# Gated delta rule on one core: level identities kept in place, triangles read from PSUM, ScalarE for level two, and scaled Y ahead of the small blocks

## The chip, the core and the metric

One core of a Trainium2 chip runs the whole program. The metric is the device time in microseconds (us) of one execution. TensorE does the matrix products and writes them to PSUM (eight banks, 0 to 7), VectorE (DVE in the rows) and ScalarE (ACT) read them, GpSimd (POOL) works on SBUF and issues indirect DMAs, SyncE (SP) issues the other DMAs. Each engine takes its instructions in the order of its own program and waits on semaphores.

## The reference, cut to what matters

```
qkvz = x @ w_qkvz ; b, a = x @ w_ba            # 16 key heads, 32 value heads, d = 128
q, k, v = silu(causal_conv4(q | k | v)) ; beta = sigmoid(b) ; g = -exp(A_log) * softplus(a + dt_bias)
q, k = l2norm(q) / sqrt(128), l2norm(k)
for t in range(256):                           # per batch element and value head
    state = state * exp(g_t)
    delta = (v_t - state @ k_t) * beta_t
    state = state + outer(k_t, delta)
    o_t = state @ q_t
y = rmsnorm(o * silu(z)) * norm_w ; out = x + y @ w_out + experts(x)
# experts: top-8 of 2048 rows for each of 8 heads: dot with h, silu, weighted sum of the rows
```

Eight batch elements of 256 tokens, width 256, all in float32.

## The kernel before, in words

A first part (0 to 284 us) normalizes x, finds the experts' rows and the gates. Then come 64 passes, each of them one key head (two value heads) of one pair of batch elements, that is 8 tasks of 128 tokens by one head. Passes are pipelined in two halves. While the *back* of pass n runs, the *front* of pass n+1 runs too, and both are woven into each engine's program by hand, in `one_pass` of each engine. Nothing but this order and the semaphores sets what runs when.

The front makes, per task, a matrix A: identity plus the strictly lower triangle of scaled k·k products with decays, stored transposed as `AT`. Its inverse is needed. The diagonal blocks of 16 are inverted on DVE by `eliminate`, `lower_products`, `lower_sums`, `lower_scaled`, `lower_block` (lines 1231 to 1273), on a copy `bk` that goes through DRAM. The inverses return from DRAM as `X16` and `XT16`. The back then doubles the block size three times (LEVELS 16, 32, 64): `level_E` (line 549) multiplies A by the inverse so far, DVE's `level` (1173) takes the product out of PSUM times a mask, which leaves the identity minus the rectangles below the diagonal blocks, as E, and `level_X` (559) multiplies by E from both sides.

What follows in the back: `four(1, 0, ...)` (line 651) gives Y for the first half of the tokens (y0), DVE's `scaled_y(0)` (1300, instructions on L1305) scales it, TensorE makes the state and the outputs from it, DVE updates RV (L1375), TensorE gives Y of the second half (y1), `scaled_y(1)`, the second outputs (o1). Next, in the same order on TensorE, stand `differences` (530, L532) of the coming pass, whose exponentials ACT takes (L841). ACT then takes the silu of the experts' scores (`silu_scores`, L824), DVE mixes the rows (`expert_mix(0)`, L1222 to L1228), does the convolution's taps of k (`tap`, L1187), ACT its silu (L813), TensorE `products(0)` (L539) and `squares(0)` (L546), and then `projection(1)` (L522).

DVE's order in a pass: expert_dots(0), second_outputs, level(0), expert_mix(0), taps(0), second_gated, level(1), strict_part (the `km` of L1278, the norms, the triangles L1197 with an addition of the identity L1200), mean_square, taps(1), level(2), expert_dots(1), causal_part, expert_mix(1), four rows of eliminate, scaled_y(0), the other rows, and so on.

POOL scales the first outputs, gathers the experts' rows (L958), and makes `MT` (L987) from `kq` and `DT` in two instructions.

Of the kernel before, what the change touches and what calls it, by code (L numbers as in the profile page):

```python
# [32 lines left out]
U32 = mybir.dt.uint32  # L33
# [25 lines left out]
C_ID, C_LE, C_GT, C_SU, C_EYE, C_MS = 0, 1, 2, 3, 4, 6  # L59
NC = C_MS + len(LEVELS)  # L60


def constants():

    i = np.arange(P)
    p, j = i[:, None], i[None, :]

    def level(n):
        off = (p // (2 * n) == j // (2 * n)) & (p // n == j // n + 1)
        return np.eye(P) - off  # L70

    eye = np.broadcast_to(np.eye(BL).reshape(1, BL * BL), (P, BL * BL))
    m = [np.eye(P), p <= j, p > j, p < j, eye[:, :P], eye[:, P:]] + [level(n) for n in LEVELS]
    m = np.stack([np.asarray(a, np.float32) for a in m], 1).reshape(P, NC * P)
    tail = np.zeros((P, 16), np.float32)
    tail[:, 0:8] = np.arange(8)
    return np.ascontiguousarray(np.concatenate([m, tail], 1))


def program(nc, x, wkq, wvz, ckq, cvv, woh, wba, dtb, alog, nw, wup, bup, wdn, bdn, wq, keys, table, consts, out):  # L80
    ctx = ExitStack()
    with ctx:
# [52 lines left out]
        def diagonal(s):  # L135
# [6 lines left out]
                 "w_kq w_vz wo_in xb_in blocks_out blocks_in inv_out inv_in "  # L142
                 "diff_t exp_done kk_t ss_t v_t e_t x_t xt_t proj_t y0_t s_t o0_t ks_t y1_t o1_t "
                 "yt_t out_t silu_s sq_s rv_s x_s xt_s tap_s z_s S_s qs_s sumsq_s yT_s "
                 "km_v kq_v ssk_v s_v at_v e_v conv_v ys0_v r1_v ys1_v xg_v acc_v rms_v elim_v dot_v "
# [8 lines left out]
        class Step:  # L154
# [10 lines left out]
            def wait(self, n=None):  # L165
# [5 lines left out]
                   rv_s=8, S_s=1, qs_s=4, z_s=2, yT_s=2, dot_v=2, xg_v=4, e_v=6, conv_v=4, km_v=1, kq_v=1, ssk_v=2,  # L171
                   s_v=1, at_v=2, rms_v=1, mix_v=1, elim_v=1, ys0_v=2, ys1_v=2, r1_v=4, acc_v=2, cols_p=1, zero_p=1,
                   gn_p=1, gm_p=8, rms_p=1, y_p=8, norm_p=1, half_v=1, o1_v=1, mt_p=2, w_vz=32, xb_in=16, wo_in=16, w_kq=32,
# [64 lines left out]
        xb = sb("xb", [P, KD, N])  # L238
# [6 lines left out]
        km = sb("km", [P, 4, P])  # L245
# [25 lines left out]
        neg2 = [sb(f"neg{i}", [P, TASKS]) for i in range(2)]  # L271
        norm2 = [sb(f"norm{i}", [P, 8]) for i in range(2)]
# [7 lines left out]
        E = sb("E", [P, TASKS, P])  # L280
        Y = E
# [27 lines left out]
        def _(sp):  # L309
# [29 lines left out]
            def one_pass(f, nx, b):  # L339

                if place["u"]:
                    sp.wait_ge(sm["proj_t"], last("proj_t"))
                    sp.wait_ge(sm["conv_v"], last("conv_v"))
                    sp.wait_ge(sm["out_t"], last("out_t"))
                if f is None:
                    load_wo((b + HEADS - 1) % HEADS)
                    return
                sp.dma_start(Wvz[:, :, :], wvz[bass.ds(f % HEADS, 1), :, :, :].rearrange("a p k c -> p (a k) c")).then_inc(sm["w_vz"], 16)
                sp.dma_start(cwv[:, :, :], cvv[bass.ds(f % HEADS, 1), :, :, :].rearrange("a p k c -> p (a k) c")).then_inc(sm["w_vz"], 16)
                sp.dma_start(xb[:, :, :], xnT[:, :, bass.ds((f // HEADS) * N, N)]).then_inc(sm["xb_in"], 16)  # L350
                if b is not None:
                    load_wo((b + HEADS - 1) % HEADS)
                for g in range(2):
                    sp.wait_ge(sm["at_v"], at("at_v", g + 1))
# [54 lines left out]
        def _(pe):  # L409
# [99 lines left out]
            def one_pass(f, nx, back):  # L509
# [6 lines left out]
                def projection(u):  # L516

                    bank = (7, 6, 7, 6, 7, 6)[u]
# [4 lines left out]
                    else:  # L523
                        for t in range(2 * (u - 4), 2 * (u - 4) + 2):
                            for k in range(KD):
                                done = mm(ps[:, bank, (t % 2) * 256:(t % 2) * 256 + 256], xb[:, k, t * P:(t + 1) * P],  # L526
                                          Wvz[:, k, 2 * P:4 * P], start=k == 0, stop=k == KD - 1)
# [31 lines left out]
                def level_X(lv, g):  # L559

                    src = XT16 if lv == 0 else XT
                    if lv:
                        pe.wait_ge(sm["xt_s"], at("xt_s", 2 * (lv - 1) + g + 1))
                    pe.wait_ge(sm["e_v"], at("e_v", 2 * lv + g + 1))
# [50 lines left out]
                if front:  # L615
                    pe.wait_ge(sm["exp_done"], at("exp_done", 2))
                    products(0, 6)
                    pe.wait_ge(sm["tap_s"], at("tap_s", 2))
                    squares(0, 7)
                    pe.wait_ge(sm["km_v"], at("km_v", 1))  # L620
                    projection(1)
                if back:
# [9 lines left out]
                    pe.wait_ge(sm["e_v"], at("e_v", 5))  # L632
# [30 lines left out]
                if front:  # L663
                    pe.wait_ge(sm["xb_in"], at("xb_in", 16))
# [34 lines left out]
        def _(act):  # L699
# [91 lines left out]
            def one_pass(nx, front, back):  # L791
# [3 lines left out]
                def take(u):  # L795
# [10 lines left out]
                    bank = (7, 6, 7, 6)[u]  # L806
# [116 lines left out]
        def _(pool):  # L923
# [80 lines left out]
            pool.wait_ge(zeroed, 7)  # L1004
# [12 lines left out]
        def _(dve):  # L1017
# [149 lines left out]
            def one_pass(nx, n, st, front=True):  # L1167
# [63 lines left out]
                def eliminate(j0, j1):  # L1231

                    x, b = halves_of(xr), halves_of(bk)
                    for j in range(j0, j1):
# [9 lines left out]
                        last_row[0] = st.did(V.tensor_tensor(v, v, o, ALU.subtract))  # L1244
# [24 lines left out]
                def lower_block():  # L1269
# [173 lines left out]
```

## Time and profile before

| what | us |
|---|---|
| median of three runs | 3256.69 (3244.61 to 3265.44) |
| the profiled execution | 3258.78 |
| its span, first to last instruction | 3257.0 |
| TensorE busy, weight loads busy | 2924.3, 2401.0 |
| VectorE busy | 2986.1 |
| GpSimd busy | 2334.4 |
| ScalarE busy | 1794.8 |

The span is longer than any engine's busy time: TensorE is busy for 90% and VectorE for 92% of it. The page's chain of the work that ended last goes through VectorE for 61%, TensorE for 24% and ScalarE for 8% of the span. The mean granted TensorE clock is 0.97. The passes fill the time from about 335 us on.

### The profile page before, as it was taken

How to read it: one execution, taken by the hardware profiler on the slowest of the kernel's cores; microseconds unless marked ns; L12 is line 12 of the kernel's file. 1: busy time of each engine (PE TensorE's matmuls, PEld its weight loads, DVE VectorE, ACT ScalarE, POOL GpSimd, SP SyncE). 2: the span in 40 equal slices, each digit the busy share in tenths (PEclk: the TensorE clock that was granted, in tenths of full speed). 3: DMA queues.
4: the chain of work that ended last, by engine and by line, in shares of the span. 5: the costliest groups of instructions: out<-in, count | busy, mean ns of one | idle time of the engine just before them, and what ended most of it. 6: DMA issues, size and time to landing. Idle time of an engine off the chain costs nothing.

```text
span 3257.0 us, 56634 instructions
## 1 busy us (share of the span) xinstructions
PE 2924.3 (90%) x18444; PEld 2401.0 (74%) x18444; DVE 2986.1 (92%) x9165; ACT 1794.8 (55%) x4175; POOL 2334.4 (72%) x2522
## 2 busy tenths in 40 slices
PE   7842899999999999999999999999999999999997
PEld 4421777777777877877787777777777877778776
DVE  4997899999999999999999999999999999999996
ACT  4321555565555655565555655556565665556554
POOL 0004788877778777878788877788778887788774
PEclk9975999999999999999999999999999999999999
DMA  2002555555555555556555555545555555545553
GB/s 63 1 1 68 151 143 143 133 146 157 140 140 137 151 146 142 136 140 161 138 143 139 146 155 137 140 133 157 145 139 136 146 158 147 144 131 142 159 142 83
DMA packets 541829, 428.00 MB, mean 131 GB/s; under 512 B 247008, under 2 KB 450784, under 8 KB 541536
## 3 DMA queue, kind: packets, MB, share of 16 engines
q1 hardware_dynamic: 476000, 222.98, 25.3%
q0 software_dynamic: 65536, 201.39, 23.5%
q8 instruction: 149, 2.44, 0.3%
q14 instruction: 144, 1.18, 0.1%
HBM read 345.61 MB, written 45.09 MB: 120 GB/s over the span
## 4 chain that ended last, share of the span: by engine, by line
DVE 61%; PE 24%; ACT 8%; issue 5%; POOL 1%; DMA 1%; POOLq 1%; DVEq 0%; SPq 0%; ACTq 0%
DVE mix L1228 12%; DVE qkv L1187 9%; PE ps L584 4%; DVE xr L1244 4%; PE ps L522 4%; DVE E L1175 4%; DVE outer L1240 4%; DVE rows L1207 3%; PE ps L526 3%; DVE xg L1154 3%; PE ps L556 3%; PE ps L569 3%; PE ps L576 3%; ACT L824 2%; ACT L841 2%
## 5 line engine op out<-in xcount | busy, mean ns | idle before, releaser
L958 POOL DMA_INDIRECT rows<-table,idx_all x1024 | 1190.2, 1162 | 370.0 <-issue 275.5
L813 ACT ACTIVATE qkv<-qkv 128x512 f32<-128x512 f32 x256 | 161.2, 630 | 644.1 <-DVE qkv L1187 644.1
L576 PE MATMUL ps<-XT,E 128*128 128x128 f32 x3072 | 400.4, 277 | 0.0
L1228 DVE SCALAR_TENSOR_TENSOR mix<-rows,zc,mix 128x256 f32<-128x256 f32 x896 | 390.6, 502 | 0.5 <-ACT zc L824 0.4
L556 PEld LDWEIGHTS ps<-X,AT 128*128 128x128 f32 x3072 | 363.0, 192 | 34.9 <-DMA X<-whole 23.2
L556 PE MATMUL ps<-X,AT 128*128 128x128 f32 x3072 | 375.6, 275 | 1.8 <-DMA X<-whole 1.7
L942 POOL TENSOR_SCALAR xg<-xg,rms 128x128 f32<-128x128 f32 x520 | 368.5, 723 | 7.0
L576 PEld LDWEIGHTS ps<-XT,E 128*128 128x128 f32 x3072 | 368.8, 192 | 0.0
L950 POOL TENSOR_SCALAR gm<-cst,gn 128x128 f32<-128x128 f32 x512 | 340.7, 681 | 6.4
L808 ACT ACTIVATE raw<-ps 128x512 f32<-128x512 f32 x256 | 153.0, 598 | 319.9 <-PE ps L522 319.9
L946 POOL COPY gn<-gates 128x8 f32<-128x8 f32 x64 | 12.3, 192 | 437.2 <-SPq L330 261.8
L569 PEld LDWEIGHTS ps<-E,XT 128*128 128x128 f32 x2048 | 265.5, 196 | 70.4 <-issue 67.7
L1187 DVE SCALAR_TENSOR_TENSOR qkv<-raw,cwkq,qkv 128x510 f32<-128x510 f32 (+2 forms) x384 | 287.7, 749 | 31.9 <-ACT qkv L809 13.4
L1175 DVE TENSOR_TENSOR E<-ps,cst 128x512 f32<-128x512 f32 x384 | 257.7, 687 | 46.2 <-PE ps L556 43.2
L1187 DVE SCALAR_TENSOR_TENSOR qkv<-raw,cwv,qkv 128x510 f32<-128x510 f32 (+2 forms) x384 | 285.4, 744 | 6.8
L522 PE MATMUL ps<-xnT,Wkq 128*128 128x512 f32 x512 | 272.4, 658 | 6.2 <-DVE km L1278 0.4
L569 PE MATMUL ps<-E,XT 128*128 128x128 f32 x2048 | 274.9, 278 | 0.5 <-DMA XT<-whole 0.5
L827 ACT ACTIVATE XT<-ps 128x512 f32<-128x512 f32 x384 | 228.1, 594 | 79.5 <-PE ps L576 73.6
L505 PE MATMUL ps<-wo,yT 128*128 128x256 f32 x1040 | 248.2, 382 | 0.0
L1207 DVE CUSTOM_DVE_ANT_0 rows<-rows,h_all 128x128 f32<-128x128 f32 x1024 | 240.0, 298 | 8.5 <-SPq L330 8.5
L522 PE MATMUL ps<-xnT,Wvz 128*128 128x512 f32 x512 | 242.5, 596 | 0.0
L526 PE MATMUL ps<-Wvz,xb 128*128 128x256 f32 x1024 | 241.9, 379 | 0.0
(165 smaller groups left out, 6352.8 us busy)
## 6 DMA issues: line engine op xcount, KB each, us to landing
Wvz<-wvz SPq DMA_DIRECT2D x64, 512.0 KB, 3.2
xb<-xnT SPq DMA_DIRECT2D x64, 512.0 KB, 4.5
whole<-AT SPq DMA_DIRECT2D x128, 256.0 KB
X<-whole SPq DMA_DIRECT2D x128, 256.0 KB, 4.4
XT<-whole SPq DMA_DIRECT2D x128, 256.0 KB, 4.8
wo<-woh SPq DMA_DIRECT2D x65, 256.0 KB, 4.5
Wkq<-wkq SPq DMA_DIRECT2D x64, 256.0 KB, 2.9
rows<-table,idx_all POOLq DMA_INDIRECT x1024
```

What stands on the lines that cost most here:

```text
L522: done = mm(ps[:, bank, :], w[:, k, :], xnT[:, k, bass.ds(pn * N, N)], start=k == 0, stop=k == KD - 1)
L526: done = mm(ps[:, bank, (t % 2) * 256:(t % 2) * 256 + 256], xb[:, k, t * P:(t + 1) * P], Wvz[:, k, 2 * P:4 * P], start=k == 0, stop=k == K ...
L556: done = mm(ps[:, g, (a % 4) * P:(a % 4 + 1) * P], AT_b[:, a, :], src[:, a, :], start=True, stop=True)
L569: done = mm(ps[:, 2 + g, (a % 4) * P:(a % 4 + 1) * P], src[:, a, :], E[:, a, :], start=True, stop=True)
L576: done = mm(ps[:, 4 + g, (a % 4) * P:(a % 4 + 1) * P], E[:, a, :], src[:, a, :], start=True, stop=True)
L942: pool.tensor_scalar(xg[:, a, :], xg[:, a, :], rms[:, a:a + 1], None, ALU.mult).then_inc(sm["y_p"], 1)
L950: pool.tensor_scalar(gm[:, a, :], mask(C_LE), gn[:, a:a + 1], None, ALU.mult).then_inc(sm["gm_p"], 1)
L958: pool.indirect_dma_start(rows[:, m, :], None, table[:, :], bass.IndirectOffsetOnAxis(ap=idx_all[:, f // 4, c:c + 1], axis=0)).then_inc(ga ...
L1175: V.tensor_tensor(E[:, 4 * g:4 * g + 4, :], ps[:, g, :].rearrange("p (a i) -> p a i", a=4), mask(C_MS + lv, 4), ALU.mult)\
L1187: ins = V.scalar_tensor_tensor(out=o, in0=i, scalar=w, in1=o, op0=ALU.mult, op1=ALU.add)
L1207: st.did(V.tensor_tensor_reduce(out=rows[:, k, 0:P], in0=rows[:, k, 0:P], in1=h2_all[:, n // 4, :], scale=1.0, scalar=0.0, op0=ALU.mult, o ...
L1228: sums[s] = st.did(V.scalar_tensor_tensor(out=mix[:, s, :], in0=rows[:, m, P:ROW], scalar=zc[:, 1, m:m + 1], in1=mix[:, s, :], op0=ALU.mul ...
```

## The change

It has these parts:

- Three buffers, one for each level, hold identities from the start. DVE writes only the rectangles into them: level 0 by a predicated copy with the mask `C_OFF`, level 2 by one copy of 64 rows by 4 x 64 elements. The rectangles of level 1 are written by ACT, in four copies of 32 rows by 4 x 32 elements, in `second_level`, and TensorE waits for them through `e_s`.
- `AT` holds the negated products and no identity and no mask. `km` is gone, and the triangles read k·k from PSUM bank 6. `nscol` is a new small column, and `scol` is made from it.
- `projection(1)` goes to bank 7 rather than 6, and waits for `ssk_v`; `squares(1)` waits for the triangles.
- DVE does `scaled_y(0)` in front of all of `eliminate`. `Y` is kept in `X` rather than `E`.
- `xb`, a copy of the pass's part of `xnT`, and its DMA are gone; `projection(4)` and `(5)` read `xnT`.

```diff
-        E = sb("E", [P, TASKS, P])
-        Y = E
+        Es = [sb(f"E{lv}", [P, TASKS, P]) for lv in range(len(LEVELS))]
+        Y = X
...
-                sp.dma_start(xb[:, :, :], xnT[:, :, bass.ds((f // HEADS) * N, N)]).then_inc(sm["xb_in"], 16)
...
-                    bank = (7, 6, 7, 6, 7, 6)[u]
+                    bank = (7, 7, 7, 6, 7, 6)[u]
...
-                    pe.wait_ge(sm["km_v"], at("km_v", 1))
+                    pe.wait_ge(sm["ssk_v"], at("ssk_v", 1))
                     projection(1)
...
-                    pe.wait_ge(sm["ssk_v"], at("ssk_v", 1))
+                    pe.wait_ge(sm["tap_s"], at("tap_s", 4))
                     products(1, 7)
-                    pe.wait_ge(sm["tap_s"], at("tap_s", 4))
+                    pe.wait_ge(sm["at_v"], at("at_v", 8))
                     squares(1, 6)
...
+                def second_level(g):
+                    act.wait_ge(sm["e_t"], at("e_t", 3 + g))
+                    for p0, c0 in ((32, 0), (96, 64)):
+                        A(Es[1][p0:p0 + 32, 4 * g:4 * g + 4, c0:c0 + 32],
+                          ps[p0:p0 + 32, g, :].rearrange("p (a i) -> p a i", a=4)[:, :, c0:c0 + 32], ACT.Copy).then_inc(sm["e_s"], 1)
...
                     take_XT(0, 1)
+                    second_level(0)
+                    second_level(1)
                     act.wait_ge(sm["xg_v"], at("xg_v", 2))
                     squares(1)
...
+            for buf in Es:
+                pool.tensor_copy(buf[:, :, :], mask(C_ID, TASKS)).then_inc(zeroed, 1)
...
-                    V.tensor_tensor(E[:, 4 * g:4 * g + 4, :], ps[:, g, :].rearrange("p (a i) -> p a i", a=4), mask(C_MS + lv, 4), ALU.mult)\
-                        .then_inc(sm["e_v"], 1)
+                    e, new = Es[lv][:, 4 * g:4 * g + 4, :], ps[:, g, :].rearrange("p (a i) -> p a i", a=4)
+                    if lv == 0:
+                        done = V.copy_predicated(e, mask(C_OFF, 4).bitcast(U32), new)
+                    else:
+                        done = V.tensor_copy(e[64:128, :, 0:64], new[64:128, :, 0:64])
+                    done.then_inc(sm["e_v"], 1)
...
-                        st.did(V.scalar_tensor_tensor(out=AT[:, a, :], in0=km[:, a // R, :], scalar=scol[:, a:a + 1], in1=DT[:, a, :],
-                                                      op0=ALU.mult, op1=ALU.mult))
-                    st.wait()
-                    V.tensor_tensor(AT[:, 4 * g:4 * g + 4, :], AT[:, 4 * g:4 * g + 4, :], mask(C_ID, 4), ALU.add).then_inc(sm["at_v"], 1)
+                        V.scalar_tensor_tensor(out=AT[:, a, :], in0=ps[:, 6, (a // R) * P:(a // R + 1) * P], scalar=nscol[:, a:a + 1], in1=DT[:, a, :],
+                                               op0=ALU.mult, op1=ALU.mult).then_inc(sm["at_v"], 1)
...
-                    V.tensor_tensor(km[:, :, :], ps[:, 6, :].rearrange("p (t i) -> p t i", t=4), mask(C_SU, 4), ALU.mult).then_inc(sm["km_v"], 1)
...
-                    level(1, 0)
-                    level(1, 1)
...
+                if back:
+                    scaled_y(0, 1, "y0_t", "ys0_v")
                 if front:
                     dve.wait_ge(sm["blocks_in"], at("blocks_in", 16))
                     dve.wait_ge(sm["zero_p"], at("zero_p", 1))
-                    eliminate(0, 4)
-                if back:
-                    scaled_y(0, 1, "y0_t", "ys0_v")
-                if front:
-                    eliminate(4, HB - 1)
+                    eliminate(0, HB - 1)
                     lower_products()
```

## Rows read from the trace of the kernel before

**Rows 1.** Busy time by stretch: ten passes, then projection(1) to y0 of one pass.
```profile
1534.00:1990.90 456.90, 428.17 (x2783) 359.91 (x2782) 430.61 (x1211) 267.23 (x632) 363.63 (x391) 0.99 0.54 143
...
1672.23:1686.84 14.61, 14.61 (x108) 12.70 (x109) 14.25 (x49) 9.50 (x23) 13.27 (x15) 1.00 0.52 140
```
**Rows 2.** L1278 over the whole run, then VectorE's timeline: where passes begin.
```profile
L1278 DVE TENSOR_TENSOR km<-ps,cst x64: 691/692/693, 300.4 to 3172.1; 128x512 f32<-128x512 f32 x64
...
1581.16 0.69 DVE L1278 TENSOR_TENSOR km<-ps,cst 128x512 f32<-128x512 f32 x1
1626.74 0.69 DVE L1278 TENSOR_TENSOR km<-ps,cst 128x512 f32<-128x512 f32 x1
1671.48 0.69 DVE L1278 TENSOR_TENSOR km<-ps,cst 128x512 f32<-128x512 f32 x1
...
3035.80 0.69 DVE L1278 TENSOR_TENSOR km<-ps,cst 128x512 f32<-128x512 f32 x1
...
3082.91 0.69 DVE L1278 TENSOR_TENSOR km<-ps,cst 128x512 f32<-128x512 f32 x1
```
**Rows 3.** TensorE's waits, whole run: us in total, times, longest us.
```profile
PE ps L584 <- DVE RV L1375: 54.7, 36, 1.6
PE ps L584 <- DVE E L1305: 52.9, 29, 2.1
```
**Rows 4.** Groups by line, VectorE, ten passes: busy us, mean ns, idle before.
```profile
L1200 DVE TENSOR_TENSOR AT<-AT,cst 128x512 f32<-128x512 f32 x20 | 14.1, 703 | 0.7
```
**Rows 5.** TensorE's timeline in a short pass: start us, duration us.
```profile
1671.18 0.95 PE L546 MATMUL ps<-ones,sq 128*128 128x1 f32 x8
1672.23 1.98 PE L522 MATMUL ps<-xnT,Wkq 128*128 128x512 f32 x4
...
1685.79 1.05 PE L584 MATMUL ps<-RV,XT 128*128 128x128 f32 x8
...
1716.96 1.98 PE L522 MATMUL ps<-xnT,Wkq 128*128 128x512 f32 x4
```
**Rows 6.** VectorE's timeline in the same pass.
```profile
1678.88 1.42 DVE L1175 TENSOR_TENSOR E<-ps,cst 128x512 f32<-128x512 f32 x2
...
1686.70 0.21 DVE L1240 TENSOR_TENSOR outer<-bk,xr 64x14 f32<-64x14 f32 x1
...
1688.33 0.74 DVE L1305 TENSOR_TENSOR E<-ps,scol 128x256 f32<-128x256 f32 x2
1688.99 0.63 DVE L1240 TENSOR_TENSOR outer<-bk,xr 64x30 f32<-64x30 f32 x1
1689.66 1.20 DVE L1244 TENSOR_TENSOR xr<-xr,outer 64x30 f32<-64x30 f32 x1
1690.89 0.18 DVE L1240 TENSOR_TENSOR outer<-bk,xr 64x24 f32<-64x24 f32 x1
...
1698.47 1.12 DVE L1375 SCALAR_TENSOR_TENSOR RV<-ps,neg,RV 128x128 f32<-128x128 f32 x4
...
1706.07 0.69 DVE L1175 TENSOR_TENSOR E<-ps,cst 128x512 f32<-128x512 f32 x1
...
1708.29 0.49 DVE L1222 SCALAR_TENSOR_TENSOR mix<-rows,zc,acc 128x256 f32<-128x256 f32 x1 [0.64 <-ACT zc L824]
```
**Rows 7.** VectorE's timeline in a middle pass.
```profile
1597.02 1.28 DVE L1240 TENSOR_TENSOR outer<-bk,xr 64x24 f32<-64x24 f32 x1
1598.33 1.19 DVE L1244 TENSOR_TENSOR xr<-xr,outer 64x24 f32<-64x24 f32 x1
```
**Rows 8.** POOL's timeline: MT in the middle and in the short pass.
```profile
1596.99 2.50 POOL L987 TENSOR_TENSOR MT<-kq,DT 128x512 f32<-128x512 f32 x2
...
1688.30 2.51 POOL L987 TENSOR_TENSOR MT<-kq,DT 128x512 f32<-128x512 f32 x2
```
**Rows 9.** ScalarE and TensorE's timelines: take(1), and a long pass's projection(1).
```profile
1718.98 0.60 ACT L808 ACTIVATE raw<-ps 128x512 f32<-128x512 f32 x1 [1.87 <-PE ps L522]
...
3036.55 3.33 PE L522 MATMUL ps<-xnT,Wkq 128*128 128x512 f32 x4
```

More of the change, by code:

```diff
@@ L57 @@
 LEVELS = [16, 32, 64]
-C_ID, C_LE, C_GT, C_SU, C_EYE, C_MS = 0, 1, 2, 3, 4, 6
-NC = C_MS + len(LEVELS)
+C_ID, C_LE, C_GT, C_EYE, C_OFF = 0, 1, 2, 3, 5
+NC = 6
 def constants():
@@ L66, in constants @@
     p, j = i[:, None], i[None, :]
-    def level(n):
-        off = (p // (2 * n) == j // (2 * n)) & (p // n == j // n + 1)
-        return np.eye(P) - off
+    off = (p // (2 * BL) == j // (2 * BL)) & (p // BL == j // BL + 1)
     eye = np.broadcast_to(np.eye(BL).reshape(1, BL * BL), (P, BL * BL))
-    m = [np.eye(P), p <= j, p > j, p < j, eye[:, :P], eye[:, P:]] + [level(n) for n in LEVELS]
+    m = [np.eye(P), p <= j, p > j, eye[:, :P], eye[:, P:], off]
     m = np.stack([np.asarray(a, np.float32) for a in m], 1).reshape(P, NC * P)
@@ L141, in program @@
                  "tr_t tr_s step_v sc_v exp_s "
-                 "w_kq w_vz wo_in xb_in blocks_out blocks_in inv_out inv_in "
+                 "w_kq w_vz wo_in blocks_out blocks_in inv_out inv_in "
                  "diff_t exp_done kk_t ss_t v_t e_t x_t xt_t proj_t y0_t s_t o0_t ks_t y1_t o1_t "
-                 "yt_t out_t silu_s sq_s rv_s x_s xt_s tap_s z_s S_s qs_s sumsq_s yT_s "
-                 "km_v kq_v ssk_v s_v at_v e_v conv_v ys0_v r1_v ys1_v xg_v acc_v rms_v elim_v dot_v "
+                 "yt_t out_t silu_s sq_s e_s rv_s x_s xt_s tap_s z_s S_s qs_s sumsq_s yT_s "
+                 "kq_v ssk_v s_v at_v e_v conv_v ys0_v r1_v ys1_v xg_v acc_v rms_v elim_v dot_v "
                  "gn_p gm_p cols_p norm_p mt_p rms_p y_p zero_p scal_step silu_e sim_v mix_v "
@@ L170, in program @@
                    y1_t=1, o1_t=1, out_t=2, silu_e=2, exp_done=2, tap_s=8, x_s=4, xt_s=6, silu_s=4, sq_s=2, sumsq_s=8,
-                   rv_s=8, S_s=1, qs_s=4, z_s=2, yT_s=2, dot_v=2, xg_v=4, e_v=6, conv_v=4, km_v=1, kq_v=1, ssk_v=2,
-                   s_v=1, at_v=2, rms_v=1, mix_v=1, elim_v=1, ys0_v=2, ys1_v=2, r1_v=4, acc_v=2, cols_p=1, zero_p=1,
-                   gn_p=1, gm_p=8, rms_p=1, y_p=8, norm_p=1, half_v=1, o1_v=1, mt_p=2, w_vz=32, xb_in=16, wo_in=16, w_kq=32,
+                   rv_s=8, S_s=1, qs_s=4, z_s=2, yT_s=2, dot_v=2, xg_v=4, e_v=4, e_s=4, conv_v=4, kq_v=1, ssk_v=2,
+                   s_v=1, at_v=8, rms_v=1, mix_v=1, elim_v=1, ys0_v=2, ys1_v=2, r1_v=4, acc_v=2, cols_p=1, zero_p=1,
+                   gn_p=1, gm_p=8, rms_p=1, y_p=8, norm_p=1, half_v=1, o1_v=1, mt_p=2, w_vz=32, wo_in=16, w_kq=32,
                    blocks_out=32, blocks_in=16, inv_out=16, inv_in=32, invt_out=16, invt_in=32)
@@ L271, in program @@
         neg2 = [sb(f"neg{i}", [P, TASKS]) for i in range(2)]
+        nscol = sb("nscol", [P, TASKS])
         norm2 = [sb(f"norm{i}", [P, 8]) for i in range(2)]
@@ L353, in one_pass @@
                 for g in range(2):
-                    sp.wait_ge(sm["at_v"], at("at_v", g + 1))
+                    sp.wait_ge(sm["at_v"], at("at_v", 4 * g + 4))
                     sp.dma_start(matrices(0, g), AT2[nx][:, 4 * g:4 * g + 4, :]).then_inc(sm["blocks_out"], 16)
@@ L525, in projection @@
                             for k in range(KD):
-                                done = mm(ps[:, bank, (t % 2) * 256:(t % 2) * 256 + 256], xb[:, k, t * P:(t + 1) * P],
+                                done = mm(ps[:, bank, (t % 2) * 256:(t % 2) * 256 + 256], xnT[:, k, pn * N + t * P:pn * N + (t + 1) * P],
                                           Wvz[:, k, 2 * P:4 * P], start=k == 0, stop=k == KD - 1)
@@ L559, in level_X @@
                 def level_X(lv, g):
-                    src = XT16 if lv == 0 else XT
+                    src, E = XT16 if lv == 0 else XT, Es[lv]
                     if lv:
                         pe.wait_ge(sm["xt_s"], at("xt_s", 2 * (lv - 1) + g + 1))
-                    pe.wait_ge(sm["e_v"], at("e_v", 2 * lv + g + 1))
+                    if lv == 1:
+                        pe.wait_ge(sm["e_s"], at("e_s", 2 * g + 2))
+                    else:
+                        pe.wait_ge(sm["e_v"], at("e_v", lv + g + 1))
                     if lv == 0 and place["u"]:
@@ L631, in one_pass @@
                             done.then_inc(sm["v_t"], 1)
-                    pe.wait_ge(sm["e_v"], at("e_v", 5))
+                    pe.wait_ge(sm["e_v"], at("e_v", 3))
                     for b in range(2):
@@ L805, in take @@
                         act.wait_ge(sm["conv_v"], last("conv_v", u + 3))
-                    bank = (7, 6, 7, 6)[u]
+                    bank = (7, 7, 7, 6)[u]
                     w = cwkq[:, u, 3:4] if u < 2 else cwv[:, u - 2, 3:4]
@@ L1003, in _ @@
             pool.memset(norm2[1][:, :], 0.0).then_inc(zeroed, 1)
-            pool.wait_ge(zeroed, 7)
+            for buf in Es:
+                pool.tensor_copy(buf[:, :, :], mask(C_ID, TASKS)).then_inc(zeroed, 1)
+            pool.wait_ge(zeroed, 10)
             one_pass(0, 0, None)
@@ L1174, in level @@
                     dve.wait_ge(sm["e_t"], at("e_t", 2 * lv + g + 1))
-                    V.tensor_tensor(E[:, 4 * g:4 * g + 4, :], ps[:, g, :].rearrange("p (a i) -> p a i", a=4), mask(C_MS + lv, 4), ALU.mult)\
-                        .then_inc(sm["e_v"], 1)
+                    e, new = Es[lv][:, 4 * g:4 * g + 4, :], ps[:, g, :].rearrange("p (a i) -> p a i", a=4)
+                    if lv == 0:
+                        done = V.copy_predicated(e, mask(C_OFF, 4).bitcast(U32), new)
+                    else:
+                        done = V.tensor_copy(e[64:128, :, 0:64], new[64:128, :, 0:64])
+                    done.then_inc(sm["e_v"], 1)
                 def tap(u, d):
@@ L1243, in eliminate @@
                         v = x[:, :, j + 1:HB, 0:m]
-                        last_row[0] = st.did(V.tensor_tensor(v, v, o, ALU.subtract))
+                        last_row[0] = st.did(V.tensor_tensor(v, v, o, ALU.add))
                 def lower_products():
@@ L1272, in lower_block @@
                     st.wait(last_row[0])
-                    last_row[0] = st.did(V.tensor_reduce(x[:, HB:BL, 0:HB], prod[:, :, :, :], AX_X, ALU.add, negate=True))
+                    last_row[0] = st.did(V.tensor_reduce(x[:, HB:BL, 0:HB], prod[:, :, :, :], AX_X, ALU.add))
                 def strict_part():
                     dve.wait_ge(sm["kk_t"], at("kk_t", 1))
-                    V.tensor_tensor(km[:, :, :], ps[:, 6, :].rearrange("p (t i) -> p t i", t=4), mask(C_SU, 4), ALU.mult).then_inc(sm["km_v"], 1)
                     dve.wait_ge(sm["ss_t"], at("ss_t", 1))
@@ L1285, in strict_part @@
                     st.wait()
-                    V.tensor_tensor(scol[:, :].rearrange("p (t r) -> p t r", t=4), cols[:, 0, :].rearrange("p (t r) -> p t r", t=4),
-                                    rk2[:, :].unsqueeze(2).broadcast_to([P, 4, R]), ALU.mult).then_inc(sm["s_v"], 1)
+                    V.scalar_tensor_tensor(out=nscol[:, :].rearrange("p (t r) -> p t r", t=4), in0=cols[:, 0, :].rearrange("p (t r) -> p t r", t=4),
+                                           scalar=-1.0, in1=rk2[:, :].unsqueeze(2).broadcast_to([P, 4, R]), op0=ALU.mult, op1=ALU.mult)\
+                        .then_inc(sm["s_v"], 1)
                     dve.wait_ge(sm["s_v"], at("s_v", 1))
-                    dve.wait_ge(sm["km_v"], at("km_v", 1))
+                    st.did(V.tensor_scalar(scol[:, :], nscol[:, :], -1.0, None, ALU.mult))
                     triangle(0)
```

4 lines of the change are left out of this document (removed).

## The prediction

> **What bounds the kernel now.** I read the busy times by stretch, then where each pass begins, then the waits, and last the timelines of one pass. In ten passes of 456.9 us VectorE is busy for 430.6 and TensorE for 428.2 us: two engines are nearly full, and neither is always so [rows 1]. A pass takes 45.6 us on the mean (2871.7 us for 63 steps). In the timelines the 62 passes after the first come in three lengths: 36 short ones of 44.74 us, like 1626.74 to 1671.48, 9 middle ones of 45.58, like 1581.16 to 1626.74, and 17 long ones of 47.1, like 3035.80 to 3082.91 [rows 2]. In a long pass four matmuls of projection(1) take 3.33 us where a short one has 1.98: the granted clock is there at its lower level, 1.2 GHz [rows 5, 9].
>
> What sets the length is a ring, and only what lies on it counts. I follow it in the short pass. From the start of projection(1) at 1672.23 TensorE runs without a gap through the levels to the end of y0 at 1686.84: 14.61 busy us in 14.61 [rows 1, 5]. VectorE takes level 2's product about when it is ready (1678.88 to 1680.30), then dots, mixes, eliminates, and ends RV at 1699.59 [rows 6]. TensorE waits for RV 36 times by 1.5 us, and 29 times for the scaled Y by 1.8 us [rows 3]. From RV the ring goes over y1, the differences, ACT's exponentials and scores, mix(0), taps of k, ACT's silu, products and squares, to the next projection(1) at 1716.96 [rows 5]. So the ring is 27.36 us from projection(1) to RV and 17.37 us back.
>
> **The change part by part.** Short pass first.
>
> *VectorE's savings before the levels.* km goes (0.69), both identity additions (2 x 0.70), both copies of level 1 (2 x 0.69): 3.5 us less a small column of about 0.2 [rows 2, 4, 6]. They lie between taps(0) and taps(1). There the ring runs on TensorE: squares end at 1672.13, km at 1672.17, and projection(1) begins at 1672.23 [rows 2, 5]. What VectorE gains turns into waiting for level 2's product. Worth on the ring: 0. If TensorE's run were not gapless, it would be worth more; that is a rival.
>
> *The new wait in front of projection(1).* It waits no longer for km, which ran beside the squares, but for a small VectorE instruction that can start only after them. Squares' end to projection(1) was 0.10; now a wake-up of about 0.04, 0.16 for the instruction, 0.06 for the other wake-up (km's end to projection(1)): 0.25. Queued behind on TensorE are all the levels, so this is +0.15 on the ring.
>
> *Level 2's copy.* The second of the two, with a quarter of the elements in half of the rows, should take about 0.35 rather than 0.69 (the nearest row is half of L1305's pair, 0.37) [rows 6]. VectorE would reach the end of mix(1) 0.34 us sooner, at 14.13 after projection(1) (it was 1686.70, thus 14.47), if nothing blocks it.
>
> *Scaled Y in front.* Now VectorE stands at y0, which TensorE delivers at 14.61. It waits about 0.5 us, and behind it wait all of elimination, the products, RV. Scaled Y runs from 14.65 to 15.39. The wait of TensorE for it (1.8 us in middle and long passes) goes. But TensorE was not the ring there: it arrives later at y1 in any case, and waits there. What is late next is RV, as in the short pass.
>
> *From scaled Y to RV.* Before: from 1689.07 to 1699.59, 10.52 us. Four row pairs that were in front now come behind: 1686.70 to 1688.33, +1.63. In the 10.52 two instructions took 0.63 and 1.20 where their like take 0.18: 1.47 us lost. They run while POOL makes MT (1688.30, 2.51 us) [rows 6, 8]. In a middle pass MT is 1 us earlier in the pass, and two instructions lose 1.28 + 1.19 - 0.36 = 2.11 us [rows 7, 8]. That is the whole difference of 0.8 us between middle and short. Scaled Y itself, whose input is in PSUM, runs beside MT unharmed (1688.33 to 1689.07).
> The Trainium skill (SBUF — State Buffer, Who interferes with whom) says that a VectorE instruction with two SBUF inputs and a GpSimd instruction that reads SBUF exclude each other, and that one with a single SBUF input is not concerned; the trace agrees, 1.20 against 0.18 and 0.74 unharmed. By this rule the position of MT against scaled Y decides the loss, which is a rival below.
> I place MT by the middle pass (1597.02 less 1581.16 + 0.75, 15.1 after projection(1)), since the additions that slowed the gathers in short passes are gone. Less 0.15 for the ring's delay and up to 0.4 for an earlier start in VectorE's wait it is 14.5 to 15. Then the loss is 1.35; bounds 1.1 (MT wholly beside wait and scaled Y but for its second half) and 2.2 (MT right behind).
> Sum to RV: 14.65 + 0.74 + 10.52 + 1.63 - 1.47 + 1.35 = 27.42. Ring: 27.42 + 17.37 + 0.15 = 44.94, that is +0.20 on 44.74.
>
> *Middle passes* become like it: -0.64. *Long passes:* TensorE comes 1.5 us later to y0, VectorE is ahead of it by less, MT falls into the mixing; from the shorter copy and the lost wait I take -0.3, between +0.2 and -0.8.
>
> *ACT's four copies.* Nearest price 0.3 each, ACT's 128x128 copies in its timeline start 0.3 apart: 1.2 us. They delay the squares' sums and take(1); ACT idles 1.87 us before take(1), which covers them [rows 9]. If that cover is gone, taps(1) come later, and VectorE has over 1.5 us there. 0.
>
> *Level 0 by predicated copy.* No row shows one. It runs at 1706.07 and again behind it, and mix(0) starts at 1708.29 by ACT's scores, after 0.64 of idling [rows 6]. The nearest row, L1175 with the same operands, has 0.69. Lower bound 0.35: nothing gained. Upper bound twice, 1.38: 1706.07 + 2.76 is 1708.83, +0.5 per pass. Taken at 0.69: 0.
>
> *xb and the rest.* One 512 KB DMA per pass goes; no wait of TensorE in these passes names xb, 0 (bounds -0.1 and 0). AT leaves sooner, but the small blocks wait for VectorE. The buffers of identities cost POOL three copies once, beside others' work: 0 to 5 us.
>
> Sum: 36 x 0.20 - 9 x 0.64 - 17 x 0.3 = 7.2 - 5.8 - 5.1 = -3.7 us on the profiled 3258.8 (span 3257.0), 2.1 above the median of the runs. Against the median: 3253.
>
> **Rivals.**
> *Freed VectorE time counts (faster).* For it: VectorE has 61% of the chain and 92% of the span. It would give up 3.5 + 0.7 us per pass; TensorE's gaps of 2.9 us (28.7 in ten passes) cap that [rows 1]. 62 x 2.9 = 180: 3075. Against it: the gapless 14.61. Chance 0.10.
> *Fewer long passes, or MT falls better (faster).* If 17 long passes become 45.2 each, 17 x 1.9 = 32, and a loss of 1.1 gives 15 more: 3205. Chance 0.18.
> *MT right behind scaled Y (slower).* POOL reaches MT as late as in short passes, at 15.4 or later: the loss is 2.2 instead of 1.35, in every pass. 62 x 0.85 = 53: 3306. It decides when MT comes after 15.1. Or the predicated copy costs twice, 62 x 0.5 = 31 more. Chance 0.16 together.
> *More long passes (slower).* The half clock comes just behind TensorE's idling before products, which wait for ACT's silu, and the new wait adds 0.15 us of idling behind it. 17 more at 2.2 us: +37, 3290. The Trainium skill (TensorE: Matmul & The Clock Gate, Part 1) says that the clock is cut when the engine was little busy shortly before; by it the new wait can only add such passes. Chance 0.06.
> *The forecast, no change.* Chance 0.50.
>
> **How the numbers follow.** A measurement tells about 1% (33 us) from nothing. Forecast 3253, own range 3225 to 3285. The range goes to 3185, leaving out the first rival, and to 3310, taking in the slower ones. Faster by over 1%: 0.10 + 0.18 + a little of the forecast's edge, 0.30. Slower: 0.16 + 0.06 less a part that stays within 1%, 0.20. Same: 0.50.
>
> **What would show it.** After: L1278, L1200 gone, VectorE's busy time down by about 4 us a pass; VectorE waiting for TensorE at level 2's copies and at L1305 by 0.5 us; no wait of TensorE for scaled Y, but 1.4 us for RV in nearly every pass; projection(1) 0.25 us behind the squares; short passes of 44.9. Wrong would be: TensorE without a wait at RV, or passes under 44.

## The result and the profile after

The changed kernel takes 3319.88 us (median of ten runs, 3317.44 to 3326.73) against 3262.55 of the kernel before: ratio 1.0181, interval 1.016 to 1.0203. It is slower by 57 us, and above my range. The profiled execution took 3317.22 us, 58.4 more than the one before. In the stretch of rows 1 (456.9 us, ten passes before and 9.8 now) VectorE's busy time is 387.0 us rather than 430.6, and TensorE's 424.3 rather than 428.2. Over the whole run VectorE is busy for 2763.3 us, 222.8 less than before, which is 3.5 us a pass; TensorE is busy for 2954.1 us, 29.8 more, in part because more of its work runs at the lower clock. Both engines now idle for a larger share of the time, and the kernel takes longer. Busy time by stretch, with the columns of rows 1 (TensorE, its weight loads, VectorE, ScalarE, GpSimd, then the granted clock):
```profile
1587.00:1596.00 9.00, 8.71 (x44) 7.04 (x45) 7.22 (x27) 6.05 (x18) 3.31 (x7) 0.81 0.79 186
...
1534.00:1990.90 456.90, 424.28 (x2738) 359.43 (x2737) 387.01 (x1150) 274.36 (x663) 353.38 (x385) 0.98 0.50 131
```
The waits of TensorE, answering [rows 3]:
```profile
PE ps L581 <- DVE RV L1379: 123.0, 63, 2.0
...
PE ps L516 <- DVE ss L1287: 23.0, 64, 0.7
```
The wait for RV comes now in all 63 passes with a back half (36 before) and is 1.96 us rather than 1.5. The wait for scaled Y (29 times before) is gone but for one of 0.5 us. In front of projection(1) a new one of 0.35 us stands in every pass.

VectorE's timeline in one pass at full clock, answering [rows 6]. projection(1) begins at 1513.99:
```profile
1502.84 0.74 DVE L1183 COPY_PREDICATED E<-cst,ps 128x512 f32<-128x512 uint32 x1 [1.69 <-PE ps L550]
...
1505.07 0.49 DVE L1230 SCALAR_TENSOR_TENSOR mix<-rows,zc,acc 128x256 f32<-128x256 f32 x1 [0.60 <-ACT zc L826]
...
1513.78 0.16 DVE L1287 TENSOR_SCALAR ss<-ps 128x4 f32<-128x4 f32 x1 [2.07 <-PE ps L540]
...
1521.37 0.43 DVE L1185 COPY E<-ps 64x256 f32<-64x256 f32 x1 [0.47 <-PE ps L550]
...
1528.65 0.76 DVE L1313 TENSOR_TENSOR X<-ps,scol 128x256 f32<-128x256 f32 x2
1529.32 0.79 DVE L1248 TENSOR_TENSOR outer<-bk,xr 64x14 f32<-64x14 f32 x1
1530.15 1.20 DVE L1252 TENSOR_TENSOR xr<-xr,outer 64x14 f32<-64x14 f32 x1
1531.38 0.17 DVE L1248 TENSOR_TENSOR outer<-bk,xr 64x24 f32<-64x24 f32 x1
...
1540.69 1.12 DVE L1379 SCALAR_TENSOR_TENSOR RV<-ps,neg,RV 128x128 f32<-128x128 f32 x4
```
VectorE's freed time is there as waits: 2.07 us for the squares, 0.47 for level 2. Scaled Y starts 14.66 us after projection(1), as soon as y0 is there. The first two instructions of the elimination lose 0.79 + 1.20 - 0.36 = 1.63 us beside POOL's MT:
```profile
1528.80 2.51 POOL L991 TENSOR_TENSOR MT<-kq,DT 128x512 f32<-128x512 f32 x2
```
TensorE's timeline in this pass and in a long one, answering [rows 5, 9]:
```profile
1512.69 0.95 PE L540 MATMUL ps<-ones,sq 128*128 128x1 f32 x8
1513.99 1.98 PE L516 MATMUL ps<-xnT,Wkq 128*128 128x512 f32 x4 [0.35 <-DVE ss L1287]
...
1527.56 1.05 PE L581 MATMUL ps<-RV,XT 128*128 128x128 f32 x8
...
1541.86 1.16 PE L581 MATMUL ps<-RV,XT 128*128 128x128 f32 x8 [1.96 <-DVE RV L1379]
1542.86 1.89 PE L520 MATMUL ps<-Wvz,xnT 128*128 128x256 f32 x8
...
1587.29 1.16 PE L581 MATMUL ps<-RV,XT 128*128 128x128 f32 x8 [1.95 <-DVE RV L1379]
1588.28 3.54 PE L520 MATMUL ps<-Wvz,xnT 128*128 128x256 f32 x8
```
Behind the wait for RV the eight matmuls of projection(5) take 1.89 us in one pass and 3.54 in the next: the granted clock is 0.81 on the mean of 1587 to 1596, so part of it ran at 1.2 GHz. Counted in the timelines, of 62 passes 24 take 45.2 to 45.5 us, 37 take 47.1 or more (two of these 47.5 and 48.7), and one 46.1. Before it was 36 of 44.74, 9 of 45.6, 17 of 47.1. In all 37 the clock falls just behind the wait for RV and costs 1.67 us (the scores' mix starts 10.38 us after RV's end instead of 8.71). In the kernel before, 16 of the 17 falls lay behind the wait for ACT's silu, at projection(1), and one behind a wait of 2.1 us for scaled Y.

### The profile page after: what moved, and what is told of

Same layout as the page of the kernel before. It is cut to its first block, busy times and chain, and to the rows that moved or that the text cites. A ratio compares the mean times of both kernels' runs of the same rounds, so it can differ in the third digit from the quotient of the medians.

```text
span 3315.3 us, 56446 instructions
## 1 busy us (share of the span) xinstructions
PE 2954.1 (89%) x18444; PEld 2441.3 (74%) x18444; DVE 2763.3 (83%) x8909; ACT 1868.5 (56%) x4431; POOL 2319.7 (70%) x2525
## 4 chain that ended last, share of the span: by engine, by line
PE 44%; DVE 41%; ACT 9%; issue 4%; POOL 1%; POOLq 1%; DVEq 0%; DMA 0%; ACTq 0%; SPq 0%
DVE qkv L1197 8%; PE ps L573 7%; PE ps L516 7%; PE ps L581 6%; DVE mix L1236 5%; PE ps L520 5%; DVE xr L1252 4%; PE ps L533 4%; PE ps L550 4%; PE ps L566 4%; DVE outer L1248 3%; PE ps L540 3%; ACT L826 2%; ACT L843 2%; ACT DT L843 2%
## 5 line engine op out<-in xcount | busy, mean ns | idle before, releaser
L962 POOL DMA_INDIRECT rows<-table,idx_all x1024 | 1170.4, 1143 | 367.2 <-issue 281.4
L520 PE MATMUL ps<-Wvz,xnT 128*128 128x256 f32 x1024 | 297.0, 443 | 0.0
L516 PE MATMUL ps<-xnT,Wkq 128*128 128x512 f32 x512 | 250.8, 613 | 23.0 <-DVE ss L1287 23.0
L581 PEld LDWEIGHTS ps<-RV,XT 128*128 128x128 f32 x1024 | 133.3, 197 | 180.0 <-DVE RV L1379 148.3
L581 PE MATMUL ps<-RV,XT 128*128 128x128 f32 x1024 | 147.9, 290 | 124.4 <-DVE RV L1379 123.0
L520 PEld LDWEIGHTS ps<-Wvz,xnT 128*128 128x128 f32 x1024 | 226.3, 227 | 37.2 <-issue 0.7
```

The lines of the kernel that those rows point to most:

```text
L516: done = mm(ps[:, bank, :], w[:, k, :], xnT[:, k, bass.ds(pn * N, N)], start=k == 0, stop=k == KD - 1)
L520: done = mm(ps[:, bank, (t % 2) * 256:(t % 2) * 256 + 256], xnT[:, k, pn * N + t * P:pn * N + (t + 1) * P], Wvz[:, k, 2 * P:4 * P], start= ...
L581: done = mm(ps[:, bank, o:o + P], lhs(b, r, a), rhs[:, a, :], start=True, stop=True)
L962: pool.indirect_dma_start(rows[:, m, :], None, table[:, :], bass.IndirectOffsetOnAxis(ap=idx_all[:, f // 4, c:c + 1], axis=0)).then_inc(ga ...
```

## The experiments

The ratios compare each kernel with the runs of the kernel before on its own chip; the profiles of two kernels can come from different chips. A "fall" is the granted clock going from 2.4 to 1.2 GHz, and "long" is a pass lengthened by one. The counts are from the profiled execution of each kernel, for the 62 passes after the first.

**One part undone: the order of scaled Y.**
```diff
-                if back:
-                    scaled_y(0, 1, "y0_t", "ys0_v")
                 if front:
...
-                    eliminate(0, HB - 1)
+                    eliminate(0, 4)
+                if back:
+                    scaled_y(0, 1, "y0_t", "ys0_v")
+                if front:
+                    eliminate(4, HB - 1)
```


> The changed kernel with one part undone: scaled Y of the first half stands again behind four rows of the elimination. Theory (ring and half clock): the ring is as long, since VectorE reaches the elimination at about 14.4 us after projection(1) and y0 is there at 14.6; MT now falls into the rows in front of scaled Y, loses 2.1 rather than 1.6 us, and TensorE waits about 1.5 to 2 us for scaled Y in place of the 1.96 us for RV. Passes at full clock 45.6 to 45.9 us. The long passes (47.1 us, 37 of them in the changed kernel) come from the wait for RV, just ahead of proj(5) and the differences; with that wait under 0.5 us the stretches at half clock there go, perhaps to 10 to 20 of another kind: 3270 to 3290 us. Rival (the order costs by itself, VectorE standing at y0): 3255 to 3265 us and a shorter ring. Rival (the order has nothing to do with it): 3320 us.

Measured: 3303.13 us, ratio 1.0105 (1.0074 to 1.0137). 40 passes take 45.59 us and RV ends at 27.95 us after projection(1): the ring is no shorter, as expected. TensorE's wait, for scaled Y, stands in front of the state's products (1.73 us in these passes, 1.52 in the long pass shown); the next wait, for RV, is gone:
```profile
1529.96 1.16 PE L581 MATMUL ps<-X,Kd 128*128 128x128 f32 x8 [1.52 <-DVE X L1313]
1530.96 1.06 PE L581 MATMUL ps<-X,MT 128*128 128x128 f32 x8
...
1539.03 1.16 PE L581 MATMUL ps<-RV,XT 128*128 128x128 f32 x8
```
There are 18 falls, all of them at projection(1), behind the wait for ACT's silu. I had 3270 to 3290; the time is higher because the falls are at the upper end of my count, and because TensorE waits nine times, 9.4 us in all, for the DMA of the inverses. The rest of the change, without the new order, costs 1% all the same. MT's place explains part of it: at 14.8 us it meets two instructions of the rows in front of scaled Y, which take 1.29 and 1.19 us, a loss of 2.1 us instead of 1.47.

**One part alone: the new order in the kernel before.** The same edit in the other direction.

> The kernel before with one part of the change alone: scaled Y of the first half in front of all rows of the elimination. Theory (the order is what moves TensorE's wait to RV and keeps it there in every pass): scaled Y at 14.65 us after projection(1), RV ends at 27.5 to 28 us, no wait of TensorE for scaled Y, a wait for RV of 1.6 to 2 us in every pass, and long passes through half clock in 20 to 40 of 62: 3285 to 3315 us. Rival (the order is harmless, the new wait in front of projection(1), AT read from PSUM or the predicated copy cost the time): 3240 to 3265 us.

Measured: 3337.90 us, ratio 1.020 (1.0156 to 1.0244), more than the whole change. VectorE's timeline, projection(1) at 1524.9:
```profile
1539.59 0.75 DVE L1305 TENSOR_TENSOR E<-ps,scol 128x256 f32<-128x256 f32 x2
...
1541.08 1.25 DVE L1240 TENSOR_TENSOR outer<-bk,xr 64x30 f32<-64x30 f32 x1
1542.37 1.19 DVE L1244 TENSOR_TENSOR xr<-xr,outer 64x30 f32<-64x30 f32 x1
```
```profile
1541.01 2.50 POOL L987 TENSOR_TENSOR MT<-kq,DT 128x512 f32<-128x512 f32 x2
```
Scaled Y is at 14.65, MT at 16.08 as in the short passes of before, and now it meets only instructions that read two tiles in SBUF ("two-input"): 2.08 us lost. Before, four rows were done by then and scaled Y ran beside MT unharmed [rows 6, 8]. RV ends at 28.25, the wait for it is 2.4 us, 43 of 62 passes are long. The order alone makes the kernel slower; the run before this one shows that the rest does so too. The two do not add up (2.0% and 1.05% against 1.8%), since the rest moves MT to 14.8, where it costs the new order less (1.63) and the old order more (2.1).

**Filling TensorE's wait for RV.** Two matmuls whose result is overwritten run where TensorE would idle.
```diff
                     finish_out(1)
+                    for _ in range(2):
+                        mm(ps[:, 0, :], ident, qkv_b[:, KCH, :], start=True, stop=True)
                     pe.wait_ge(sm["r1_v"], at("r1_v", 4))
```


> The changed kernel, with two added float32 matmuls of 128x512 into PSUM bank 0 ahead of TensorE's wait for RV (their result is overwritten by y1, nothing is left out). They take 1.73 us and lie in the wait of 1.96 us. Theory (the wait for RV is what lets the clock fall, and 37 long passes are 1.67 us longer for it): nearly all passes 45.45 us, 3258 us, 3255 to 3275; the wait for RV reads 0.2 to 0.3 us. Rival (the ring alone is longer and the clock falls for another reason, such as the smaller wait in front of projection(1) or the load from xnT): no change, 3315 to 3325 us, with as many long passes.

Measured: 3326.81 us, ratio 1.0158 (1.0112 to 1.0204): no gain. Yet no pass is slow behind RV any more (8.70 to 8.93 us from RV to the mix in all 62). 37 passes are long at another place, behind the waits for ACT's silu and for the norms:
```profile
1611.02 1.13 PE L533 MATMUL ps<-qkv 128*128 128x128 f32 x8 [0.96 <-ACT qkv L811]
1611.99 0.95 PE L540 MATMUL ps<-ones,sq 128*128 128x1 f32 x8
1613.29 3.37 PE L516 MATMUL ps<-xnT,Wkq 128*128 128x512 f32 x4 [0.36 <-DVE ss L1289]
```
My theory named one idle stretch as the cause and was wrong in that: where one is closed, the fall comes at the next. So a rival was open again: the number of falls could be fixed whatever TensorE does.

**Filling both waits.** The two matmuls as above and, ahead of products:
```diff
                     pe.wait_ge(sm["exp_done"], at("exp_done", 2))
+                    if back:
+                        mm(ps[:, 6, :], ident, qkv_b[:, KCH, :], start=True, stop=True)
                     products(0, 6)
```


> The changed kernel with added float32 matmuls of 128x512 in both of TensorE's waits: two in the one for RV, into bank 0, and one ahead of products(0), into bank 6, where the wait for ACT's silu is 0.95 us. All results are overwritten, nothing is left out. With RV's wait alone filled the stretches at half clock only moved to projection(1). Theory (each idle stretch of TensorE can let the clock fall, and with both filled none is left): all passes 45.45 us, none long, 3250 to 3265 us. Rival (the number of falls is fixed and has nothing to do with idling): 3315 to 3335 us, long passes as many as before, elsewhere.

Measured: 3257.41 us, ratio 0.9984 (0.9955 to 1.0013). 57 passes of 45.40 us, 4 of 45.19, one of 46.14, none long. The waits, as above:
```profile
PE ps L516 <- DVE ss L1291: 23.0, 64, 0.7
...
PE ps L581 <- DVE RV L1383: 14.9, 60, 0.3
...
PE ps L533 <- ACT qkv L813: 9.1, 2, 4.7
```
No fall of the clock is left in these passes, so their number is not fixed. Three matmuls more per pass make the changed kernel faster by 62 us. All of it is clock, since the passes without a fall are as long as before (45.40 and 45.45 us). Behind what is left of the waits, 0.35 and 0.25 us, no fall comes; so the new wait in front of projection(1) causes none by itself.

**The same in the kernel before.** First the one matmul ahead of products, then also one ahead of the wait for scaled Y (`mm(ps[:, 0, :], ident, qkv_b[:, KCH, :], ...)`). (The first of the two expectations puts all 17 falls behind the wait for ACT's silu; it is 16.)

> The kernel before, with one added float32 matmul of 128x512 into bank 6 ahead of products(0), in the wait of 0.95 us for ACT's silu; its result is overwritten. In the kernel before all 17 long passes fall to half clock just behind this wait. Theory: they go, 17 x 2.37 = 40 us less, 3215 to 3235 us, if the waits for RV (1.52 us) and for scaled Y (1.98 us) don't let the clock fall in their turn. Rival (the number of falls is fixed): they appear behind RV or scaled Y, each costing 1.7 us, 3245 to 3270 us.

> The kernel before with one added matmul of 128x512 ahead of products(0) and one ahead of TensorE's wait for scaled Y. With products alone filled, 9 falls were left, all in passes where TensorE waits 2 us for scaled Y. Theory: they go too; all passes 44.7 to 45.6 us, the ring of the kernel before without the clock: 3215 to 3235 us, against 3257 us of the changed kernel so filled: the ring of the change is longer by 0.4 to 0.6 us. Rival: the added matmul lengthens short passes, where TensorE does not wait for scaled Y: 3250 us or more.

Measured: 3243.40 us, ratio 0.9941 (0.9919 to 0.9963), and 3238.26 us, ratio 0.9909 (0.9878 to 0.9939). With the first, the falls at projection(1) are gone, and 9 passes are long behind the wait for scaled Y, where the state's eight matmuls read 1.88 us:
```profile
416.28 1.88 PE L584 MATMUL ps<-E,Kd 128*128 128x128 f32 x8 [2.04 <-DVE E L1307]
```
With the second no fall is left; one pass of 62 is over 46.3 us. The first result lies between the two theories; the second supports idling again. Against 3257 us of the changed kernel filled in the same way, the kernel before is 19 us shorter. Its own ring without the clock is shorter still: the added matmuls lengthen its short passes from 44.74 to 44.89 us, while they add nothing to the passes of the changed kernel.

**The wait in front of projection(1).**
```diff
+                    if lv == 1 and g == 0 and f is not None:
+                        pe.wait_ge(sm["ssk_v"], at("ssk_v", 1))
...
-                    squares(0, 7)
-                    pe.wait_ge(sm["ssk_v"], at("ssk_v", 1))
+                    if back:
+                        pe.wait_ge(sm["xt_s"], at("xt_s", 1))
+                    squares(0, 4 if back else 5)
                     projection(1)
...
-                    V.tensor_scalar(ss[:, 1, :], ps[:, 7, 0:4], 1e-6, None, ALU.add).then_inc(sm["ssk_v"], 1)
+                    V.tensor_scalar(ss[:, 1, :], ps[:, 4 if back else 5, 0:4], 1e-6, None, ALU.add).then_inc(sm["ssk_v"], 1)
```


> The changed kernel, with squares(0) in PSUM bank 4 (bank 5 in the first pass) so that projection(1) waits no longer for the reading of the norms. TensorE's wait of 0.35 us in front of projection(1) goes; VectorE's part of the ring from projection(1) to RV stays. Theory (the wait is on the ring): 0.35 us less in each of 62 passes, 22 us, if the number of long passes stays at 37: 3298 us, 3280 to 3305. Since passes of another length can meet the half clock more or less often, 10 long passes more or fewer would be 17 us. Rival (the wait is hidden, or MT's position takes it back): 3320 us.

Measured: 3307.52 us, ratio 1.0105 (1.006 to 1.015). The way from mix(0) to projection(1) is 8.44 us rather than 8.93, but MT is at 15.0 or 15.7 after it instead of 14.8 and costs more; RV ends at 28.0 or 28.3, and TensorE waits for it 2.2 to 2.45 us. Passes at full clock are 45.15 and 45.44. So about 0.2 us of 0.49 stay; 32 passes are long. The wait of 0.35 us is gone here and the falls still come behind the wait for RV, so they do not need it. With this and both waits filled:

> The changed kernel with squares(0) in bank 4 and both waits filled with added matmuls. Passes at full clock of 45.15 to 45.45 us as with bank 4 alone, since MT falls later in the ring there and takes back part of the 0.35 us; no long passes if the idling theory holds: 3235 to 3255 us. If falls only move: 3300 us.

3244.77 us, ratio 0.9935 (0.9911 to 0.996), as expected.

**MT left out, then moved.** The product `kq * DT` is replaced by a memset; this kernel leaves out MT's part of the output and only measures time.

> The changed kernel, with POOL's product MT <- kq, DT left out: MT is filled with zeros, which reads nothing from SBUF. The outputs lack the part that MT carries. Theory (MT shuts out VectorE's instructions with two SBUF inputs for 1.6 us on the ring): outer and xr of the elimination take 0.18 us each, RV ends at 26.2 us after projection(1) instead of 27.8, TensorE waits 0.4 us for it instead of 1.96, passes at full clock 43.8 us, and the long passes behind RV go; some may come behind the wait for ACT's silu, as in the kernel before: 3155 to 3205 us. Rival (the slow instructions are DRAM or elimination itself): ring unchanged, 3300 to 3325 us.

Measured: 3184.60 us, ratio 0.9755 (0.9718 to 0.9792). Elimination and RV, projection(1) at 1513.36:
```profile
1528.68 0.15 DVE L1246 TENSOR_TENSOR outer<-bk,xr 64x14 f32<-64x14 f32 x1
1528.87 0.17 DVE L1250 TENSOR_TENSOR xr<-xr,outer 64x14 f32<-64x14 f32 x1
...
1538.45 1.12 DVE L1377 SCALAR_TENSOR_TENSOR RV<-ps,neg,RV 128x128 f32<-128x128 f32 x4
```
RV ends at 26.21, TensorE waits 0.37 us for it, 41 passes take 43.87 us, 20 are long, all at projection(1). The two slow instructions were MT's doing, and 1.6 us of the ring with them. Then with MT kept (`make_MT(g)` is one of its two instructions, and the third and fourth argument of `gather` say which of the eight gathers it does):
```diff
+                gather(f, 1, 0, 4)
+                pool.wait_ge(sm["low_v"], at("low_v", 1))
+                make_MT(0)
+                gather(f, 1, 4, 7)
+                pool.wait_ge(sm["conv_v"], at("conv_v", 3))
+                make_MT(1)
+                gather(f, 1, 7, 8)
...
                     st.wait(last_row[0])
+                    dve.sem_inc(sm["low_v"], 1)
                     last_row[0] = st.did(V.tensor_reduce(low[:, :, :], prod[:, :, :, :], AX_X, ALU.add))
```


> The changed kernel with MT kept, but its two instructions moved in POOL's program to places where VectorE reads at most one SBUF tensor: the first behind VectorE's lower_products (beside the sums and the gated outputs, 1.5 us), the second behind taps(2) (beside RV, 1.04 us); gathers of the second half stand in front of and between them. Theory (the lock between MT and two-input instructions is on the ring): outer and xr back to 0.18 us, RV ends at 26.2 to 26.7 us after projection(1) instead of 27.8, passes at full clock 43.9 to 44.3 us, about 20 long passes behind ACT's silu as in the run without MT: 3185 to 3210 us. Rival (the loss only moves to other instructions, or POOL's later gathers become the bound): 3290 to 3330 us.

> The same, and squares(0) in bank 4, and one added matmul ahead of products(0). Theory: 0.3 us less per pass and no passes lengthened by half clock: passes of 43.6 to 44.0 us, 3140 to 3170 us, faster than the kernel before by 3 to 4%. Rival: falls move to another idle stretch, 3180 us.

Measured: 3257.75 us, ratio 0.9971 (0.9954 to 0.9988), and 3265.28 us, ratio 0.9989 (0.9969 to 1.0008). The first gains 62 us on the changed kernel, about half by the ring (passes of 44.92 us) and half by fewer falls. That is less than I expected: RV ends at 26.82, but from RV to the mix it is 9.18 us rather than 8.70, since the second half of MT now meets the taps behind RV:
```profile
1510.97 2.50 DVE L1206 SCALAR_TENSOR_TENSOR qkv<-raw,cwv,qkv 128x510 f32<-128x510 f32 x2
```
Two taps take 1.52 us elsewhere. Of 1.6 us, 0.5 came back. 19 passes are long at projection(1). The second missed: with squares(0) in bank 4 RV's wait is 1.57 or 2.2 us, unfilled, and the clock falls behind it 21 times. All 21 falls come behind a wait of 2.2 us, of which there are 35; none comes behind the 26 waits of 1.57 to 1.7 us.

**The best version.** MT moved, squares in bank 7, one matmul ahead of products and one ahead of RV's wait.

> The changed kernel with MT moved (as in the run before, passes of 44.92 us at full clock, RV's wait 0.97 us) and two added matmuls of 128x512: one ahead of products(0), one ahead of the wait for RV, both in a wait and overwritten. squares(0) is back in bank 7. Theory: the 19 long passes, which lie behind ACT's silu there, go: 19 x 1.75 = 33 us less than 3258 us, 3220 to 3232 us, the fastest of all. Rival (falls move again, as with squares(0) in bank 4): 3250 to 3265 us.

Measured: 3219.66 us, ratio 0.986 (0.9841 to 0.988). 60 passes of 44.87 us, none long. It beats the kernel before by 1.4% and the changed one by 3%.

## Why the prediction was wrong

It failed at one rival that I made small, more passes at half clock, and at one term of the sum, the +0.20 us a pass for the ring.

*The half clock.* I kept the long passes at 17 and gave more of them a chance of 0.06, with the new wait of 0.15 us in front of projection(1) as their cause. It is behind the wait for RV that they fall. My own sum said that this wait would come in nearly every pass, but it put no price on what such a wait does to the clock. In the kernel before none of the 36 waits of 1.5 us had a fall behind it; at 1.96 us 37 of 62 do, 1.67 us each. The 20 long passes more are 33 us. Filled waits show the same price: 3319.9 - 3257.4 = 62 us in the changed kernel, 3262.6 - 3238.3 = 24 us in the one before, 38 us of difference, some of it because the added matmuls cost the kernel before a little time. The Trainium skill (TensorE: Matmul & The Clock Gate, Part 1) says that the clock follows how busy the engine was; the runs agree, 37 long passes with the waits open and none with both filled. The wait for RV is not the only one that counts: with it alone filled, the falls came at projection(1).

*The ring at full clock.* 45.45 us a pass against my 44.94 and 44.74 before. Step by step:
- VectorE's 3.5 us of savings are worth nothing directly: the trace agrees. They stand as waits of 2.07 and 0.47 us. No run has these savings by themselves.
- The new wait in front of projection(1): 0.15 was forecast (0.25 less 0.10); the row has 0.35 in place of 0.10, so +0.25.
- Scaled Y at 14.65: 14.66 measured. Level 2's copy takes 0.43, not 0.35; VectorE waits 0.13 us for y0, not 0.5. Right in kind.
- RV's end at 27.42: 27.81 measured. The loss to MT was put at 1.35 and is 1.63. MT stands at 14.81, inside my 14.5 to 15; I credited scaled Y with covering more of it than it does. The remaining 0.1 us I have not placed.
- Middle passes -0.64: they became 45.45, thus -0.13. I had called MT's place the whole difference of 0.8 us between middle and short passes; by my own rows it is 2.11 - 1.47 = 0.64 of it.
- Long passes -0.3: those of the changed kernel take 47.12, the same as before.

My sum with the measured terms is 36 x 0.71 - 9 x 0.13 = 24 us for the ring, where I had -3.7 together with the clock. With the 33 us of the 20 long passes more it is 58 us, against 58.4 measured. The filled kernels give the ring 19 us (3257.4 against 3238.3) or, as ratios to the kernel before on their own chips, 0.75%, which is 24 us.

*Right, as far as the trace tells:* no wait of TensorE names ACT's four copies, and the predicated copy (0.74 against 0.69) costs nothing, since mix(0) still waits 0.60 us for ACT. No wait names the missing xb. The rival that VectorE's time counts was wrong, as I held. The mechanism of the slower rival, MT right behind scaled Y, is real: it is what the order alone in the kernel before does.

*Open:* why RV's wait of 1.96 us lets the clock fall in 37 passes and not in the other 25, why waits of 1.5 to 1.7 us at the same place bring none, and why a closed stretch handed its falls to the next in the same number, I have not settled. In these runs the falls went once the long waits were filled; whether a given wait brings one is not foretold by its length alone. The ring's +0.25 us in front of projection(1) was taken away by one run, which moved MT and lost part of it again; what the other parts of the change cost by themselves no run shows.

## What to carry to other kernels

Find the ring that sets a pass, over all engines, before pricing an edit: 35 us less VectorE work in ten passes bought nothing, and a reordering that removed TensorE's wait for scaled Y, found in fewer than half of the passes, put one of 1.96 us for RV into every pass. Where a wait of the matmul engine stays in a tuned loop, ask what the clock does behind it, and fill it with matmuls into a bank that is about to be overwritten: here that gained 62 us and 24 us without touching the work, but in the changed kernel only with both waits filled; filling the wait for RV alone gained nothing. Put a two-input instruction of GpSimd beside VectorE work with at most one SBUF input: the part of MT that met two-input taps in its new place cost 0.5 us again.

## What the runs showed of the hardware

A VectorE instruction of 0.18 us with two SBUF inputs takes 1.19 to 1.29 us beside GpSimd's product MT. One that reads PSUM and a column is unharmed (0.76 for the pair), and without the product all are at 0.18.

The same pairing costs GpSimd time. Its `tensor_scalar` of 128x128 takes 0.60 us beside VectorE's kq (PSUM times a mask, one input in SBUF), and 0.84 beside the mix, which reads two tiles in SBUF. In the changed kernel, same pass as above:
```profile
1524.15 0.60 POOL L946 TENSOR_SCALAR xg<-xg,rms 128x128 f32<-128x128 f32 x1
```
```profile
1525.55 0.84 POOL L946 TENSOR_SCALAR xg<-xg,rms 128x128 f32<-128x128 f32 x1
```
GpSimd's gathers took 1.40 and 1.47 us, rather than 0.95, where VectorE's two-input additions (0.69 us each) ran in the kernel before. With the additions gone MT stands 1.27 us earlier (14.81 instead of 16.08 after projection(1)), although it does not depend on them. These two gathers are 1.0 us of it; most of the rest is that projection(1) itself comes 0.25 us later.

A predicated copy of 128x512 from PSUM takes 0.73 us, and a copy of 64x256 0.43.
